# The first product of each inverse group reads a copy with the constant already on its diagonal

## The edit

For step 0 of every group GpSimd adds a scaled identity to the new Y and writes the sum to Z (two additions of 128x390 for each half). The 24 products of that step take Z as moving operand in place of Y, and the four identity products of that step are left out. The stationary operand stays Y. In the next seam the additions stand behind `shifted` and ahead of `turn` of step 11; in group 0 they stand behind both corners. The corner of the scaled matrix now holds the constant as well, so the plain value is kept in `alpha`, which GpSimd writes first and VectorE and the first `turn` read. The reduction over the edge leaves the corner out in step 0.

```diff
+        Z = [t.rearrange("p (t h n) -> p t h n", t=2, n=N) for t in (spare[:, 2 * HW:4 * HW], front.take(2 * HW))]
...
-                pool.tensor_scalar(edge_y[k][:, NPATCH:N], gdw[:, 2 * g + k, 0:1], cscale[:, 0:1], None,
-                                   ALU.mult).then_inc(d_ok[k], 1)
+                pool.tensor_scalar(alpha[k][:, :], gdw[:, 2 * g + k, 0:1], cscale[:, 0:1], None,
+                                   ALU.mult).then_inc(alpha_ok, 1)
+                pool.tensor_scalar(edge_y[k][:, NPATCH:N], gdw[:, 2 * g + k, 0:1], cscale[:, 0:1], DROP_T, ALU.mult,
+                                   ALU.add).then_inc(d_ok[k], 1)
+
+            def dropped(g, k):
+
+                pool.wait_ge(x_ok[k], STEPS * g + 1)
+                for t in range(2):
+                    pool.tensor_tensor(Z[k][:, t], Y[k][:, t], eye_drop[:, :].unsqueeze(1).broadcast_to([128, HH, N]),
+                                       ALU.add).then_inc(z_ok, 1)
...
                     if it < 2:
-                        pool.tensor_scalar(corner_to, edge_y[k][:, NPATCH:N], KEEP, dot_turn[k][:, 0:1], ALU.mult,
+                        if it == 0:
+                            pool.wait_ge(alpha_ok, 2 * g + k + 1)
+                        old = alpha[k][:, :] if it == 0 else edge_y[k][:, NPATCH:N]
+                        pool.tensor_scalar(corner_to, old, KEEP, dot_turn[k][:, 0:1], ALU.mult,
                                            ALU.add).then_inc(d_ok[k], 1)
...
             for k in range(2):
                 corner(0, k)
+            for k in range(2):
+                dropped(0, k)
             for g in range(GROUPS):
                 for n in range(STEPS):
                     it = n // 2
                     for k in range(2):
                         if n % 2 and it:
                             shifted(g, it, k, 1)
+                        if n == STEPS - 1 and g < GROUPS - 1:
+                            dropped(g + 1, k)
                         turn(g, n, k)
...
                 if it < 2:
-                    dve.tensor_tensor_reduce(out=dot_out[k][:, :], in0=edge[:, :], in1=edge[:, :], scale=1.0,
+                    summed = slice(0, NPATCH if n == 0 else N)
+                    dve.tensor_tensor_reduce(out=dot_out[k][:, summed], in0=edge[:, summed], in1=edge[:, summed], scale=1.0,
...
-                    dve.scalar_tensor_tensor(dot[k][:, :], edge[:, NPATCH:N], DROP_S if n % 2 else DROP_T,
+                    if n == 0:
+                        dve.wait_ge(alpha_ok, 2 * g + k + 1)
+                    by = alpha[k][:, 0:1] if n == 0 else DROP_S if n % 2 else DROP_T
+                    dve.scalar_tensor_tensor(dot[k][:, :], edge[:, NPATCH:N], by,
...
                 src = (S if n % 2 else Y)[k]
+                moving = src if n else Z[k]
+                if n == 0:
+                    pe.wait_ge(z_ok, 4 * g + 2 * k + 2)
                 for h in range(HH):
                     for u in range(2):
                         for t in range(2):
-                            pe.matmul(P[k][halves[t], u, h, :], src[halves[u], t, h, 0:NPATCH], src[halves[u], t, h, :],
+                            pe.matmul(P[k][halves[t], u, h, :], src[halves[u], t, h, 0:NPATCH], moving[halves[u], t, h, :],
                                       start=(h == 0), stop=False)
                 then()
-                if n < 4:
+                if 0 < n < 4:
                     by = drop_s if n % 2 else drop_t
```

More of the change, by code:

```diff
@@ L163, in build @@
         eye = sb("eye", [128, N])
-        eye_gamma, eye_center, eye_stay, eye_back = (sb(f"eye_{x}", [128, N]) for x in ("gamma", "center", "stay", "back"))
+        eye_gamma, eye_center, eye_stay, eye_back, eye_drop = (
+            sb(f"eye_{x}", [128, N]) for x in ("gamma", "center", "stay", "back", "drop"))
         drop_t, drop_s = (sb(f"drop_{x}", [128, NPATCH]) for x in "ts")
+        alpha = [sb(f"alpha{k}", [128, 1]) for k in range(2)]
         wedge = sb("wedge", [128, PAIRS, H, VA])
@@ L304, in build @@
                              "gbc_done", "cscale_ok"))
+        z_ok, alpha_ok = (sem(n) for n in ("z_ok", "alpha_ok"))
         gcls_done, gcls_step, gcls_ok = (sem(n) for n in ("gcls_done", "gcls_step", "gcls_ok"))
@@ L521, in _ @@
                     pool.wait_ge(eye_ok, 2)
-                    for dst, by in ((eye_gamma, GAMMA), (eye_center, CENTER), (eye_stay, STAY), (eye_back, BACK)):
+                    for dst, by in ((eye_gamma, GAMMA), (eye_center, CENTER), (eye_stay, STAY), (eye_back, BACK), (eye_drop, DROP_T)):
                         pool.tensor_scalar(dst[:, :], eye[:, :], by, None, ALU.mult).then_inc(eye_ok, 1)
@@ L593, in _ @@
             pool.wait_ge(cscale_ok, 1)
-            pool.wait_ge(eye_ok, 12)
+            pool.wait_ge(eye_ok, 13)
             for k in range(2):
                 corner(0, k)
+            for k in range(2):
+                dropped(0, k)
             for g in range(GROUPS):
@@ L1142, in _ @@
             dve.wait_ge(masks_ok, 5)
-            dve.wait_ge(eye_ok, 12)
+            dve.wait_ge(eye_ok, 13)
             for k in range(2):
@@ L1600, in _ @@
             keep_warm(2, 1)
-            pe.wait_ge(eye_ok, 12)
+            pe.wait_ge(eye_ok, 13)
             pe.wait_ge(late_in, LATE)
```

## What the kernel has to compute

```python
def moore_penrose_iter_pinv(x, iters=6):
    abs_x = jnp.abs(x)
    col = abs_x.sum(axis=-1)
    row = abs_x.sum(axis=-2)
    z = jnp.swapaxes(x, -1, -2) / (jnp.max(col) * jnp.max(row) + 1e-15)
    I = jnp.eye(x.shape[-1], dtype=x.dtype)
    for _ in range(iters):
        xz = x @ z
        z = 0.25 * z @ (13.0 * I - xz @ (15.0 * I - xz @ (7.0 * I - xz)))
    return z
...
pinv = moore_penrose_iter_pinv(expB, pinv_iters)
prod = expA @ (pinv @ (expC @ v_aug))
```

## The kernel as it stood

| | before |
|---|---|
| time, median of 3 runs | 523.27 us (521.45 to 526.28) |
| profiled execution | 523.58 us |
| its span | 521.8 us |
| TensorE matmul busy | 473.0 us (91%) |
| VectorE busy | 338.2 us (65%) |
| ScalarE busy | 270.9 us (52%) |
| GpSimd busy | 269.8 us (52%) |

### Its profile

The page is one execution under the profiler, slowest core; times in us unless marked ns, Lnnn a source line. Parts: engine busy times, 40 slices in busy tenths (PEclk is TensorE's granted clock), DMA queues, the critical chain, the costliest instruction groups (busy, mean ns, idle before and its releaser), DMA issues.

```text
span 521.8 us, 21324 instructions
## 1 busy us (share of the span) xinstructions
PE 473.0 (91%) x8649; PEld 377.5 (72%) x8649; DVE 338.2 (65%) x884; ACT 270.9 (52%) x1047; POOL 269.8 (52%) x570
## 2 busy tenths in 40 slices
PE   7989999997999879998998979998778999999991
PEld 7867777775776567675776757676566999999991
DVE  4346777777588878789688988987684333333321
ACT  1135555554467666776567756765121544555540
POOL 5222332250468865788368865786023255566632
PEclk9979999999999999999999999999556999999997
DMA  7268000000100000000000011120011133323322
GB/s 256 101 261 351 3 0 0 1 1 1 63 4 4 4 4 5 19 4 21 3 4 19 6 33 36 34 66 19 10 25 39 17 46 46 48 40 45 42 29 23
DMA packets 12829, 22.63 MB, mean 43 GB/s; under 512 B 2400, under 2 KB 9728, under 8 KB 12608
## 3 DMA queue, kind: packets, MB, share of 16 engines
q1 hardware_dynamic: 7696, 16.38, 9.1%
q0 software_dynamic: 4608, 4.72, 6.5%
q10 hardware_dynamic: 432, 0.21, 0.2%
HBM read 17.25 MB, written 4.06 MB: 41 GB/s over the span
## 4 chain that ended last, share of the span: by engine, by line
PE 62%; POOL 17%; DVE 6%; issue 5%; DMA 4%; ACT 4%; SPq 1%; POOLq 0%; DVEq 0%; ACTq 0%
POOL area L590 10%; PE sx L1443 6%; PE sx L1714 6%; PE sx L1532 5%; PE sx L1549 5%; PE sx L1427 4%; PE sx L1539 4%; PE bank L1729 4%; PE duo L1729 4%; PE sx L1718 4%; POOL edge_s L570 3%; DMA out<-area,idx_add 3%; PE sx L1434 3%; POOL dot_turn L572 2%; PE sx L1376 2%
## 5 line engine op out<-in xcount | busy, mean ns | idle before, releaser
L1532 PEld LDWEIGHTS sx<-area 64*64 64x64 f32 x4608 | 87.7, 134 | 27.0 <-issue 6.6
L1532 PE MATMUL sx<-area 64*64 64x65 f32 x4608 | 90.7, 220 | 1.4 <-issue 1.3
L1549 PE MATMUL sx<-spare,outer_l 64*64 64x390 f32 x768 | 87.9, 503 | 0.0
L640 POOL DMA_INDIRECT out<-area,idx_add x24 | 40.6, 1693 | 51.8 <-DVE area L1345 27.4
L590 POOL TENSOR_TENSOR area<-area,eye_stay 128x390 f32<-128x390 f32 x48 | 46.3, 977 | 2.0
L1047 DVE SCALAR_TENSOR_TENSOR area<-area,sx 128x780 f32<-128x780 f32 x48 | 45.8, 955 | 0.3
L572 POOL COPY dot_turn<-dot 128x1 f32<-128x1 f32 x144 | 31.5, 218 | 19.5 <-DVE dot L1066 13.6
L826 ACT ACTIVATE area<-sx,area 128x128 f32<-128x128 f32 x144 | 39.7, 374 | 2.4 <-PE sx L1718 1.8
L1509 PE MATMUL bank<-ident,col 64*64 64x64 f32 x384 | 29.8, 227 | 10.1 <-DVE col L1042 6.6
L1714 PE MATMUL sx<-area 128*128 128x128 f32 x288 | 37.5, 282 | 1.6 <-issue 0.8
L816 ACT COPY area<-duo 128x128 f32<-128x128 f32 x24 | 6.4, 265 | 61.6 <-PE duo L1706 61.6
(11 more groups left out here) (312 smaller groups left out, 1124.9 us busy)
## 6 DMA issues: line engine op xcount, KB each, us to landing
w2a<-w SPq DMA_DIRECT2D x1, 4608.0 KB, 14.2
area<-xp SPq DMA_DIRECT2D x8, 384.0 KB, 8.7
big<-w SPq DMA_DIRECT2D x1, 3072.0 KB, 22.1
big<-w SPq DMA_DIRECT2D x16, 96.0 KB, 2.5
front<-b SPq DMA_DIRECT2D x1, 768.0 KB, 3.7
x_rows<-front SPq DMA_DIRECT2D x16, 48.0 KB, 2.0
out<-hid SPq DMA_DIRECT2D x16, 48.0 KB, 2.3
tokw<-tok_w SPq DMA_DIRECT2D x1, 576.0 KB, 5.7
```

Of the source, the lines that this page charges most:

```text
L640: pool.indirect_dma_start(out=out, out_offset=bass.IndirectOffsetOnAxis(ap=idx_add[:, j:j + 1], axis=0), in_=yout[j % 2], in_offset=None, ...
L1532: pe.matmul(P[k][halves[t], u, h, :], src[halves[u], t, h, 0:NPATCH], src[halves[u], t, h, :], start=(h == 0), stop=False)
L1549: last = pe.matmul(P[k][halves[t], u].rearrange("p h n -> p (h n)"), outer_l[k][halves[u], t, :], outer_r[k][halves[u]].rearrange("p h n - ...
```

## On the chip

The edit cost 2.2% of the run time.

| | before | after |
|---|---|---|
| time, median | 523.52 us (4 runs, 521.45 to 526.28) | 534.78 us (4 runs, 532.8 to 542.32) |
| ratio | 1 | 1.0222, 95% interval 1.0175 to 1.0269 |
| profiled execution | 523.58 us | 532.8 us |
| its span | 521.8 us | 530.7 us |
| matmuls in the profile | 8649 | 8585 |

The run of 542.32 us was disturbed: it is in the median of four but not in the ratio, and the median of the other three is 533.86 us. The change made the kernel 2.2% slower.

What follows compares the result with a forecast made beforehand. TensorE was taken to bound each group's first four products, with VectorE and GpSimd also holding the seam before; three seams at +9.3 us and the first group at +0.8 summed to +10.1 us. Forecast 532.5 us, range 526.5 to 537.

Steps and rivals of the forecast that it cites:

- the three places where one group passes into the next: Three seams between groups: each next product starts 3.1 us later, saved blocks already counted; +9.3 us together.
- the start of the first group: First group, corners ahead of the copies: about 2.1 us of waiting against 1.3 saved, +0.8 us.
- The sum of +10.1 us: Whole kernel: +9.3 us for three seams plus +0.8 us for the first group.
- The chain at the seam: First seam, GpSimd's order: half 0's corners end at 191.8 us, next Y 193.6, second Z 195.5, its corners about 197.0.
- The end of the seam: First seam, after the second corners: outer product ends at 198.5 us, next product starts at 198.8 instead of 195.69.
- The saved products: First step of each group: eight identity blocks of 0.66 us removed from TensorE, 5.3 us, all on the path.
- The reason that lies under the sum: Seams: additions of 0.91 us stand between shifted copy and turn on GpSimd, delaying turn, corners and next Y.
- The strongest way to the other side: Products after a seam: GpSimd and VectorE slack absorbs the delay, full 5.3 us kept, 518 us; faster by over 1%: 0.06.

## Looking back

### Why the prediction was right, and which term was off

The main cause of the slowdown is the time that the sixteen additions take on GpSimd. A kernel that made them and let nothing read them took 538.9 us, and the same kernel without them 524.9 us: 13.9 us for sixteen instructions of 0.94 us, 15.0 us in all. The 13.9 us hold what the additions draw after them, TensorE's lower clock in the seams among it. The kernel before took 523.5 us and the changed one 534.8 us.

Direction and size. The prediction was 532.5 us in a range of 526.5 to 537; measured were 534.8. It summed +9.3 us for the three places where one group passes into the next and +0.8 us for the start of the first group. The profiles show +10.0 us (49.9 against 39.9 us for the three stretches) and +3.9 us (53.7 against 49.8). The three places lost 4.6, 2.2 and 3.3 us where 3.1 was forecast for each, so the agreement of their sum is better than that of its parts. The sum of +10.1 us on the 523.27 us then known makes 533.4 us, and no reason was given for the 0.9 us between that and the forecast. The 13.9 us of the whole inverse are more than the 11.3 us between the medians; in the profiled pair the parts ahead of and behind the inverse happened to be 5.0 us shorter. That the sum came within 1.2 us of the difference of the medians is therefore in part luck.

The chain at the seam. The prediction followed GpSimd's order: additions, turn, corners, last shifted copy, next Y, additions again, turn, corners. It put the second Z at 195.5 us and the second corners at 197.0; the trace, set to the same start, has 195.7 and 197.2. This was the part that carried the sum, and it held within 0.2 us at each step. At the next Y that is in part luck: the first turn took 0.66 us in place of the 0.95 counted, and VectorE's border product took 1.00 us beside GpSimd's shifted copy, against 0.36 us in the kernel before, which the prediction did not have.

The end of the seam. It put the next product at 198.8 us; measured were 199.95, so 4.3 us were lost at the first seam and not 3.1. Of the rest, most was TensorE's clock, which the prediction left out: its granted value over the stretch fell from 1.00 to 0.70, and 48 matmuls took 1.59 us in place of 0.93. With idle products that kept the clock at 1.00 the seam was 1.0 us shorter, but the other two were not shorter and the time stayed at 534.7 us. The clock is a side term: in those two the first outer product behind the wait took 0.67 us, full speed, without the idle products too, against 1.30 us in the first. The prediction also did not see that TensorE transposes the next edge ahead of the last outer product of the step, and so waits for VectorE, which stands behind the same corner.

The start of the first group was mis-sized: +0.8 us against +3.9. The prediction took 2.1 us of waiting, which leaves only 0.3 us beside two additions of 0.91 us for the corners ahead of them. In the trace GpSimd first finishes the four small corner instructions, 1.7 us behind the start of Y (136.31 us); two of them took 0.58 and 0.66 us beside VectorE's scaling of Y, in place of 0.26 and 0.28. The first product starts 3.7 us behind the start of Y (138.29 against 134.58 us), not 0.7 us as before (138.39 against 137.72). The clock then stood at half, and this product took 1.58 us. With unread additions the first group lost only 1.4 us, so here, and only here, the wait for Z itself was the larger part (2.5 us).

The saved products. The prediction counted the eight identity blocks, 0.66 us each, as on the path in the kernel before, 5.3 us, and took them as saved in full inside its sum. With the additions in place, taking the blocks out shortened the three seams by 2.1 us together (52.1 us with unread additions and identity blocks, 49.9 in the changed kernel), while the wait for Z cost 2.5 us at the start of the first group. The whole inverse differs by 0.5 us. In the medians the difference is 4.1 us, with ratios whose intervals overlap (1.0258 to 1.0331 and 1.0175 to 1.0269). What the blocks gave back with the additions in place is open between these; the 4.0 us that the sum took as saved in the three seams were not reached by the profiles.

The reason that lies under the sum, the place of the additions ahead of turn and corner, was only partly borne out. With the additions moved behind both, the inverse was 2.7 us shorter in the profile, not the 6 us that this reason gave, and the time was 535.4 us. GpSimd was then on the chain without a gap from the last shifted copy to the second Z. It had become the longest order in the seam, and in both orders tried, its 3.6 us of added work lengthen it. How much of that a better order gives back is open, between 0.4 and 1.8 us per seam.

With Z written by VectorE in one instruction of 1.02 us for each half the kernel took 528.5 us: 6.2 us better than on GpSimd, and still 0.95% (0.54 to 1.36%) slower than before. The Trainium skill, in "GPSIMD Engine Reference", section "Performance versus the Vector engine", has an addition of two tensors take 1.96 times as long on GpSimd as on VectorE, for 2048 columns. This case agrees nearly: two additions of 390 columns took 1.85 us on GpSimd, and VectorE's pass over 780 columns, which also scaled them, 1.02 us, a factor of 1.8.

The strongest way to the other side, that slack behind the seam would take the delay back, did not come about: the stretches from the first apply to the next seam took 44.4 and 44.2 us in both kernels, before and after.

### What to carry to other kernels

A low busy share says little about an engine that works in order beside others: GpSimd was 52% busy, and 3.6 us of work put into a hand-over that lasted 12.4 us made it 3.5 us longer at the same clock, though TensorE had less to do. Before moving work from a saturated engine, write down the receiving engine's order at that place, with durations, and follow what waits behind each entry; the moved instruction delays all of it, also what does not read its result. Make the moved work and leave it unread in one kernel, and take it away in the next: the pair prices the occupation, with the clock that it costs, apart from any wait for the result.

### What the runs showed of the hardware

VectorE and GpSimd hold each other up for whole instructions. The edge reduction on VectorE, over 64 columns, took 0.21 to 0.22 us at most places. In the kernel with the additions behind the corner it fell beside one of them in the first seam, as this timeline shows (start us, us, engine, line):

```profile
193.17 1.96 POOL L563 TENSOR_TENSOR spare<-area,eye_drop 128x390 f32<-128x390 f32 x2
194.27 0.94 DVE L1082 CUSTOM_DVE_ANT_0 dot_out<-edge_y 128x64 f32<-128x64 f32 x1
195.09 0.91 POOL L606 TENSOR_TENSOR area<-area,eye_back 128x390 f32<-128x390 f32 x1
195.25 0.77 DVE L1089 SCALAR_TENSOR_TENSOR dot<-edge_y,alpha,dot_part 128x1 f32<-128x1 f32 x1
```

It took 0.94 us and ended at 195.21 us, just behind GpSimd's pair (195.13); the next one, on a single column, took 0.77 us in place of 0.16 to 0.22 and ended with GpSimd's next instruction. In the changed kernel the border product of the first seam took 1.00 us beside a shifted copy (192.47 and 192.33 us), against 0.36 us in the second half of the same seam. The other way round, GpSimd's instruction on one column took 1.39 us in place of 0.28 beside the end of VectorE's scaling of Y and its writing of Z. The Trainium skill, in "SBUF — State Buffer", section "Who interferes with whom", says that a VectorE instruction with two inputs in SBUF contends with a GpSimd instruction that reads SBUF, and that the port pair which the two engines share is an exclusive lock. The rows agree: VectorE's eviction, which has one of its wide inputs in the sum memory, ran beside an addition in the changed kernel and took its usual 0.96 us.

VectorE's scaling of Y, which reads one wide tensor only, holds GpSimd up as well. At the start of the first group of the changed kernel (start us, us, engine, line):

```profile
135.26 0.63 DVE L1040 TENSOR_SCALAR area<-big,cscale 128x780 f32<-128x780 f32 x1
135.31 0.66 POOL L554 TENSOR_SCALAR alpha<-gdw,cscale 128x1 f32<-128x1 f32 x1
```

The one-column instruction ended at 135.97 us, just behind the scaling (135.89), and took 0.66 us in place of 0.28. The turn of the first seam took 0.95 us in the kernel before, from 187.24 us, beside the scaling that ends at 188.16; behind the additions, with no scaling beside it, it took 0.66.

TensorE's granted clock went to half, the lower of its two levels, at the start of the first group of the changed kernel, behind 3.15 us with no matmul (135.14 to 138.29 us). It also stood at half in the first seam, at 0.53 between 191 and 193 us and at 0.50 until 201. With idle products in these waits it read 1.00 at the start of the first group and in all three seams. The time did not change by that (534.71 against 534.78 us, ratios 1.0220 and 1.0222), though the first seam was 1.0 us shorter in the profile: for most of the seam the chain was not on TensorE.
